# Criss-cross attention: row energies at the end of a first-stage step, their maxima first in the next one, and four slots for the row exps

**Profiler page.** One profiled execution on the slowest core, in us unless ns is written; L12 is line 12 of the kernel. 1 busy time (PEld: TensorE's weight loads), 2 busy tenths in 40 slices (PEclk: granted clock), 3 DMA queues, 4 the chain that ended last, 5 costly groups with the idle time before them and its releaser, 6 DMA issues.

```text
span 569.0 us, 10413 instructions; the slowest of 8 cores (557.9 to 569.0 us)
## 1 busy us (share of the span) xinstructions
PE 460.2 (81%) x3903; PEld 305.6 (54%) x3903; DVE 383.1 (67%) x682; ACT 260.6 (46%) x638; POOL 93.6 (16%) x138
## 2 busy tenths in 40 slices
PE   0499999999989999987879999999587765442780
PEld 0245544545435555544657777777586665442770
DVE  2799888898768888875767777777665733321540
ACT  0467676767656666654756667776620000000000
POOL 1021212121242222102312222222110000000000
PEclk9999999999989999999999999999987955655755
DMA  5447677766454555597899999999989997999988
GB/s 148 166 137 237 211 220 207 216 214 208 115 152 115 165 151 163 144 248 213 218 239 278 283 297 303 295 295 283 289 247 245 300 358 218 311 329 229 302 327 332
DMA packets 126049, 133.85 MB, mean 235 GB/s; under 512 B 6448, under 2 KB 117040, under 8 KB 126000
## 3 DMA queue, kind: packets, MB, share of 16 engines
q1 hardware_dynamic: 95088, 88.10, 54.4%
q10 hardware_dynamic: 30912, 45.09, 24.8%
HBM read 87.17 MB, written 46.01 MB: 234 GB/s over the span
## 4 chain that ended last, share of the span: by engine, by line
DMA 29%; PE 26%; DVE 20%; ACT 14%; SPq 3%; issue 3%; ACTq 1%; DVEq 0%
PE bank L1030 13%; DMA col_tile<-v_dram 11%; DVE xl L771 7%; PE pair L1152 7%; DMA x_last<-in_x 6%; ACT xh L591 5%; DMA out<-planes 4%; ACT row_st L631 4%; DMA col_tile_moved<-v_dram 3%; PE pair L1190 2%; ACT col_exp L700 2%; DVE stats L801 2%; DMA wqk_in<-in_wqkT 2%; DVE xl_mid L778 2%; DMA v_tile<-v_dram 2%
## 5 line engine op out<-in xcount | busy, mean ns | idle before, releaser
L1152 PE MATMUL pair<-roww,v_tile 128*128 128x192 f16 x864 | 78.8, 249 | 12.8 <-DVE planes L973 6.4
L1152 PEld LDWEIGHTS pair<-roww,v_tile 128*128 128x128 f16 x864 | 72.4, 99 | 20.7 <-DVE planes L973 8.9
L997 DVE SCALAR_TENSOR_TENSOR planes<-pair,u_col,planes 128x384 f32<-128x384 f32 x54 | 32.3, 615 | 48.6 <-PE pair L1190 48.6
L794 DVE SCALAR_TENSOR_TENSOR v_tile<-bank,v_tile 128x512 f16<-128x512 f32 x72 | 49.0, 682 | 9.6 <-ACT v_tile L644 8.9
L771 DVE SCALAR_TENSOR_TENSOR xl<-x_block,sc_tab,xh 128x1536 f16<-128x1536 f32 x24 | 43.6, 1818 | 12.9 <-ACT xh L591 12.8
L1190 PE MATMUL pair<-colw,col_tile 96*128 96x96 f16 x528 | 36.6, 244 | 19.1 <-DMA col_tile<-v_dram 15.7
L644 ACT ACTIVATE v_tile<-bank 128x512 f16<-128x512 f32 x72 | 42.5, 591 | 18.8 <-PE bank L1030 17.4
L631 ACT ACTIVATE row_st<-pair,stats 96x96 f32<-96x96 f32 x96 | 31.0, 330 | 39.5 <-DVE stats L801 39.5
L1030 PE MATMUL bank<-wv_hi,xh_mid 128*128 128x512 f16 x112 | 43.5, 388 | 3.3 <-DVE xl_mid L778 1.2
L973 DVE SCALAR_TENSOR_TENSOR planes<-pair,u_row,planes 128x384 f32<-128x384 f32 x72 | 40.5, 610 | 7.5 <-PE pair L1152 6.9
L1190 PEld LDWEIGHTS pair<-colw,col_tile 96*128 96x128 f16 x528 | 33.2, 120 | 21.5 <-issue 17.6
(11 more groups left out here) (150 smaller groups left out, 949.6 us busy)
## 6 DMA issues: line engine op xcount, KB each, us to landing
x_block<-in_x ACTq DMA_DIRECT2D x24, 768.0 KB, 4.9
v_dram<-v_tile SPq DMA_DIRECT2D x72, 256.0 KB, 3.0
planes<-in_x SPq DMA_DIRECT2D x24, 576.0 KB, 6.5
out<-planes ACTq DMA_DIRECT2D x18, 768.0 KB, 18.7
v_tile<-v_dram SPq DMA_DIRECT2D x52, 256.0 KB, 7.2
col_tile<-v_dram SPq DMA_DIRECT2D x30, 384.0 KB, 14.5
x_mid<-in_x ACTq DMA_DIRECT2D x28, 256.0 KB, 3.3
col_tile_moved<-v_dram SPq DMA_DIRECT2D x18, 384.0 KB, 28.4
```

Of the source, the lines that this page charges most:

```text
L794: dve.scalar_tensor_tensor(out=v_tile[tile_slot(q)][:, :, 1, :], in0=v_ps[q % 2].rearrange("p (g c) -> p g c", g=CH), scalar=1.0 / P_SCALE ...
L997: dve.scalar_tensor_tensor(out=columns, in0=c_ps[t % 8].rearrange("p (l n) -> p n l", l=L), scalar=u_col[:, 0:1], in1=columns, op0=ALU.mul ...
L1152: last = pe.matmul(into[:, j * S:(j + 2) * S], v[:, g, half, :], roww[b % 2][:, a, 2 * j:2 * j + 2, :].rearrange("p s n -> p (s n)"), star ...
```

**Old kernel.**

| | before |
|---|---|
| median of 3 runs | 572.3 us (570.07 to 572.56) |
| the profiled execution: time, span of its slowest core | 570.89 us, 569.0 us |
| PE busy over the span | 460.2 us (81%) |
| DVE busy | 383.1 us (67%) |
| ACT busy | 260.6 us (46%) |
| from 55 to 100 us (first stage): PE, DVE, ACT busy | 44.75, 40.06, 31.03 of 45 us |
| the same stretch: granted TensorE clock, DMA share | 1.00, 0.72 |
| from 310 to 460 us: granted clock, DMA share | 0.96, 1.00 |
| from 460 to 569 us: granted clock, DMA share | 0.55, 0.93 |

**Computes.**

```python
# x: (8, 512, 96, 96); wq, wk: (64, 512); wv: (512, 512)
q = jnp.einsum('nchw,oc->nohw', x, wq) + bq[None, :, None, None]
k = jnp.einsum('nchw,oc->nohw', x, wk) + bk[None, :, None, None]
v = jnp.einsum('nchw,oc->nohw', x, wv) + bv[None, :, None, None]
e_row = jnp.einsum('ncyx,ncyi->niyx', q, k)
e_col = jnp.einsum('ncyx,ncix->niyx', q, k)
e_col = jnp.where(diag, NEG, e_col)
attn = jax.nn.softmax(jnp.concatenate([e_row, e_col], axis=1), axis=1)
a_row, a_col = attn[:, :w], attn[:, w:]
out = jnp.einsum('niyx,ncyi->ncyx', a_row, v) + jnp.einsum('niyx,ncix->ncyx', a_col, v)
return gamma * out + x
```

**Modification.** In the first stage TensorE's energies of block b move from after the projection of step b + 1 to the end of step b. VectorE's row maxima of block b - 1 move from the middle of step b to its start, ahead of the xl split. The staging buffer of a block's row exps gets four slots, and four semaphores, in place of two. The instructions of each kind and their number stay the same.

```diff
-        row_st = at("row_st", [S, 2, BL], F32, A_AT + 2 * CH * P * 2 + BLOCK)
-        assert A_AT + 2 * CH * P * 2 + 3 * BLOCK <= PLANE[2]
+        RS = 4
+        row_st = at("row_st", [S, RS, BL], F32, A_AT + 2 * CH * P * 2 + BLOCK)
+        assert A_AT + 2 * CH * P * 2 + (1 + RS) * BLOCK <= PLANE[2]
...
-        s_rst = [sem(f"row_exp_stored{i}") for i in range(2)]
+        s_rst = [sem(f"row_exp_stored{i}") for i in range(RS)]
...
-                sp.dma_start(row_exp_dram[:, b, :], row_st[:, b % 2, :]).then_inc(s_rst[b % 2], 16)
+                sp.dma_start(row_exp_dram[:, b, :], row_st[:, b % RS, :]).then_inc(s_rst[b % RS], 16)
...
-                        sp.wait_ge(s, 16 * NB // 2)
+                        sp.wait_ge(s, 16 * NB // RS)
...
-                if b >= 2:
-                    act.wait_ge(s_rst[b % 2], b // 2 * 16)
+                if b >= RS:
+                    act.wait_ge(s_rst[b % RS], b // RS * 16)
                 for r in range(L):
                     line = b * L + r
-                    last = act.activation(row_st[:, b % 2, r * S:(r + 1) * S], line_of(er_ps, r), ACT.Exp,
+                    last = act.activation(row_st[:, b % RS, r * S:(r + 1) * S], line_of(er_ps, r), ACT.Exp,
...
             for b in range(NB):
+                if b > 0:
+                    row_max(b - 1)
                 if b + 1 < NB:
                     split_lo(b + 1)
                 else:
...
                 if b + 2 < NB:
                     block_powers(b + 2)
                 if b > 0:
-                    row_max(b - 1)
                     value_lo(b - 1)
                 if b + 2 < NB:
                     block_scale(b + 2)
                 if b + 3 < NB:
                     block_amax(b + 3)
+            row_max(NB - 1)
             value_lo(NB - 1)
-            row_max(NB - 1)
...
                 if b + 2 < NB:
                     turn_amax(b + 2)
                 if b > 0:
-                    row_energies(b - 1)
                     early_values(b)
                 if b + 2 < NB:
                     spread_scale(b + 2)
-            row_energies(NB - 1)
+                row_energies(b)
```

**Estimate beforehand.** The prediction took a VectorE and ScalarE loop to bound the first stage's step, with TensorE next; 0.21 us over 21 or so steps saves 4.4 us, and 572.3 - 4.4 gives 567.9 us, range 565.5 to 571.0.

**After the run.** New time over old: 0.9951, so close to no change.

| | before | after |
|---|---|---|
| median | 570.07 us (15 runs) | 567.49 us (15 runs) |
| ratio of after to before | | 0.9951, 95% interval 0.9928 to 0.9973 |
| steps of the first stage, the last one apart | 5.52 us six times, 5.56, then 5.64 us 14 times | 5.52 us 21 times |
| its last step | 5.17 us | 5.16 us |
| from TensorE's second projection to the second stage's first values | 128.5 us | 126.2 us |

The kernel became faster by 0.5% (0.27% to 0.72%), 2.8 us of 570. Ratios and spans here leave out the slow runs, in which the cores of one die showed a lower granted clock, such as one of the changed kernel's 15, at 623.26 us. The last four lines of the table are distances between the starts of TensorE's matmuls in the two traces; the first three of these agree within about 0.1 us on all 8 cores.

What follows compares the result with a forecast made beforehand.

Steps and rivals of the forecast that it cites:

- The main cause: First stage: maxima and exps leave the 5.63 us loop of VectorE and ScalarE, exps fill ScalarE's 1.75 us idle, TensorE bounds next.
- the 5.04 us of the prediction: First stage: VectorE's own work per step, taken as 5.63 us less its 0.59 us of idle.
- The saving of a step: First stage: the steady step falls from 5.63 to about 5.42 us, 0.21 us saved per step.
- TensorE's wait for the transposed maxima: First stage, between last projection matmul and transposition: about 0.2 us idle, as the matmul occupies some 0.16 of 0.37 us.
- the two small scale matmuls: Missing from the first stage's last steps of 5.16 us; estimated at 0.25 us together, giving a step of about 5.42 us.
- The number of steps: First stage: the saving of 0.21 us counts over the 21 or so steps in the loop, 4.4 us.
- the later stages shift whole: Later stages start on the first stage's results and should shift whole, with little of the 4.4 us lost to memory.
- The slots: Row exps' staging buffer: the four slots only keep the exps from waiting for stores; no size given.
- The way to the other side: First stage: TensorE waits for late exps or half swaps, step some 5.8 us, kernel about 576 us; chance of slower 0.07.

**Why the prediction was right in its way and too large in its size.**

**The main cause, as predicted.** The kernel became 2.8 us faster (0.5%) mainly because the first stage's steady step fell from 5.64 to 5.52 us. Before, a loop of VectorE and ScalarE set the first stage's steady step: xl split, powers, row maxima, row exps, next xh split, next xl split, 5.64 us round, with ScalarE idle for 1.75 us ahead of the exps. The change makes the energies a step earlier and takes their maxima first, so that the exps fill that idle time. The chain after has only TensorE on it, at 5.52 us a step. That TensorE is the bound, and was not before, is shown by leaving 4 of its 12 projection matmuls out of each step: the changed kernel's step falls from 5.52 to 4.96 us and the kernel to 0.9815 of the one before, while in the old order the steady step stays at 5.64 us. At 4.96 us a step VectorE was busy for 44.69 of 45 us, so its own work is a little under the 5.04 us of the prediction.

**Both moves are needed.** The energies have one PSUM buffer. With only the energies moved, TensorE waits at the step's end for exps whose maxima still come in mid-step: mean step 5.86 us, kernel 0.6% slower. With only the maxima moved, VectorE waits for energies that come after the projection and after the transposition of its own magnitudes: step 5.88 us, kernel 1.0% slower. Both were run with two slots.

**The saving of a step: 0.21 us predicted, 0.12 us measured.** This term failed first. The prediction took TensorE's wait for the transposed maxima as 0.37 us less the 0.16 us that a projection matmul occupies, and checked it with an estimate of 0.25 us for the two small scale matmuls that the stage's last steps lack. But 0.25 us pass between the start of the last projection matmul and the transposition also where its input was ready 0.13 us (early steps of before) or 0.64 us (changed kernel) ahead, so only 0.12 us of the 0.37 were a wait, and the two small matmuls cost 5.52 - 5.16 = 0.36 us. The spacing inside the projection itself was right: its 12 matmuls start 1.80 us apart from first to last, 0.164 us each, at a granted clock of 1.00, the 2.4 GHz level. The Trainium skill, "TensorE: Matmul & The Clock Gate", section "Back-to-back issue gap", gives N / 2.4 + 2.5 ns as the gap of an isolated matmul at the full clock, 162.5 ns for 384 columns; the 0.164 us measured here, in a stream, agrees with it. The hand-over to the transposition, a matmul of another form, was 0.09 us longer than this spacing.

**The number of steps: 21 predicted, 14 measured.** This term failed too. At the stage's start VectorE and ScalarE were ahead: the xl part of a block was ready 1.67 us before its projection (42.28 against 43.95). So TensorE ran six steps at 5.52 us and one at 5.56 and caught up by 0.12 us in each; once that lead was down to 1.10 us (104.30 against 105.40), TensorE waited 0.12 us a step for the magnitudes and kept the loop's 5.64 us, for 14 steps. VectorE's xl splits were 5.64 us apart all the while, as the chain of the kernel before has them near the stage's start:

```profile
40.46 1.82 DVE xl L771
...
46.10 1.82 DVE xl L771
...
51.74 1.82 DVE xl L771
```

So their chain looked like 21 equal steps. What counts at the stage's end is the sum over TensorE's steps: 14 x 0.12 = 1.7 us. To it comes 0.6 us at the end, where the last values no longer stand behind a block's energies, and about as much (9.46 to 10.04 us) is given back in the first step, which now has energies. Net of the stage: 1.7 us, against 4.4 us predicted; the whole kernel gained 2.8 us with an interval of 1.5 to 4.1 us. What lies above 1.7 us is within the measurement's uncertainty and is not explained.

The mean span of the 8 cores scatters less than the slowest core's time and hints at where it may come from: 563.77 us before (18 runs), 562.76 with four slots in the old order (10 runs) and 560.94 in the changed kernel (14 runs), each known to some 0.3 or 0.4 us. By these the two moves are worth about 1.8 us, close to the 1.7 of the stage, and the slots alone about 1.0 us, for which the traces show no cause. It is a hint and no more, as the runs were not all made together.

**The time itself came out close by luck.** The forecast was 567.9 us and 567.49 were measured. But the start of the sum, 572.3 us from three runs, was 2.2 us above the median of 15, 570.07, and the saving of 4.4 us was 1.6 us above the measured 2.8. The two errors nearly cancelled. That the later stages shift whole is not shown either way by so small a saving; where the first stage was shortened by 13.1 us, with 4 of the 12 projection matmuls left out of the changed kernel, they did not.

**The slots: taken as a side matter, and they carry the result.** The prediction gave them one clause, that they keep the exps from waiting for stores, and priced nothing. With the new order and two slots the kernel took 1.0029 (0.9994 to 1.0064) of the time before, against 0.9951 with four: ScalarE waited 16.5 us in 14 waits for stores on the slowest core, and steps grew to 7.3 us. The traces show two reasons.

First, the exps moved earlier in their step and their store hardly did: it waits in its queue behind a store of values that VectorE finishes late in the following step. Before, the exps that start at 99.59 us are stored from 106.22 on, and with two slots their slot is wanted again two steps later, at 99.59 + 2 x 5.64 = 110.87: 4.65 us for the store to land. In the changed kernel exps start at 98.24, their store at 106.10, and two steps later is 109.28: two slots would leave 3.18 us. The two stores, before and after:

```profile
106.22 1.55 SPq L380 DMA_DIRECT2D row_exp_dram<-row_st  x1
```

```profile
106.10 0.50 SPq L381 DMA_DIRECT2D row_exp_dram<-row_st  x1
```

Second, the stores took longer to land. These are their times on the slowest core, before, in the changed kernel (both from 30 to 160 us), and in the new order with two slots (the whole stage):

```profile
DMA to landing us min/median/max: 2.1/2.1/4.0
```

```profile
DMA to landing us min/median/max: 2.1/3.6/5.3
```

```profile
DMA to landing us min/median/max: 1.9/4.0/5.9
```

Before, such a store was issued 4.3 us after a load of x (768 KB, landing in a median of 4.9 us), in the changed kernel 2.9 us after one (106.22 less 101.93, 106.10 less 103.20), so the two now share more of their time. That this is what slows the store is not shown by a run of its own. In the old order four slots left the stage's steps as they were, and the kernel took 0.9965 (0.9929 to 1.0002) of the time.

**The way to the other side did not happen.** The prediction feared most that TensorE, whose energies now stand in order behind the exps and the half swaps of the same step, would wait for them, with some 0.5 us of slack over each. In the changed kernel the last exp of a step ends at about 105.1 us, the swap at 105.2, and the energies start at 106.03, straight after the spread at 105.93: the slack is some 0.8 us and no wait is seen. With two slots it did happen, through the stores.

**What to carry to other kernels.**

Before pricing the removal of a wait, find the same hand-over in a step where nothing is waited for: the engine's own pace often stands in the same trace, and what it takes there is the floor. Count the steps on the engine that will be the next bound, not on the one that is bound now, as a lead at the stage's start hides the loop for several steps. When an operation moves earlier in its step but the release of its buffer does not, the buffer needs more slots; price that as a part of the change, and from more than the landing times of the kernel before, as they can grow with it.

**What the runs showed of the hardware.**

Stores of 144 KB of row exps, though size, queue and source are the same, took 2.1 to 5.3 us to land within one stage on the slowest core of the changed kernel (median 3.6), and up to 6.2 us on another core; before the change they took 1.9 to 4.4 us over all 8 cores. The Trainium skill, "DMA: Bandwidth & Descriptors", section "Latency and other measured facts", says that the HBM part of a DMA's fixed cost grows with the load on HBM, from 0.2 us on average to 2 us at high load. The direction agrees, but the spread here, 3.2 us on the slowest core, is more than that step, and no run here isolates the load.

Removing a third of TensorE's projection work from the old order made the kernel 1.0% slower, with waits for late stores of up to 4.8 us. And where the first stage became 13.1 us shorter, the kernel gained only about 7.8 us: the granted clock from 310 to 460 us was 0.87 to 0.90 on the 8 cores there, 0.91 to 0.94 in the changed kernel and 0.91 to 0.96 before. Whether the clock or memory took the rest is open.
